# Spreading the expert lists over the partitions by products of the shifted lists, and more filler products, in a decoder layer with routed experts

## What was changed

The two marks for each pair become one mark (`row_no` equal to the row number), made for all eight pairs by one instruction in bf16. The lists themselves are spread by eight products of a broadcast column of `same_expert` with the shifted lists, issued behind the product that makes `idx_f`. The marks are counted by two bf16 products with ones. All sums are read at once, behind the first two `expert_in`. The numbers of fillers change: 15 to 18, 12 to 17, and 1 + 2 around the counting in place of 2, these into another bank. GpSimd makes the bf16 ones.

```diff
@@ -594,7 +594,8 @@
         row_no = bv_sb[:, 0:P]
         first_half = bv_sb[:, P:P + 1]
         idx_f, again, keep, spare = (bv_sb[:, P + 8 * r:P + 8 * (r + 1)] for r in range(1, 5))
-        marks = [attn[:, :], attn_t[:, :, :].rearrange("p k n -> p (k n)")]
+        marks = o_region[:, 1536:2048].bitcast(BF16).rearrange("p (i n) -> p i n", i=E // 2)
+        ones_b = attn[:, 0:P // 2].bitcast(BF16)
         unused = o_region[:, 0:1024].rearrange("p (i n) -> p i n", i=E // 2)
         mix = o_region[:, 1024:2048].rearrange("p (i n) -> p i n", i=E // 2)
         y_sum = [rest[:, D * r:D * (r + 1)] for r in range(2)]
@@ -1003,6 +1004,8 @@
             pool.wait_ge(same_ready, 1)
             pool.affine_select(out=chunks_before, in_=same_expert, compare_op=ALU.is_gt, fill=0.0, base=0,
                                pattern=[[1, P]], channel_multiplier=-1).then_inc(const_ready, 1)
+            pool.wait_ge(g_full, NG)
+            pool.memset(attn[:, 0:P // 2], BF16_ONES).then_inc(const_ready, 1)
 
             pool.wait_ge(picked, 2)
             pool.wait_ge(affin_stored, 16)
@@ -1462,26 +1465,22 @@
             dve.wait_ge(const_ready, 15)
 
 
-            def mark(i):
-                if i >= 2:
-
-                    dve.wait_ge(pair_sums, i - 1)
-                link(dve.tensor_scalar(marks[i % 2][:, 0:P], ident[:, :], idx_f[:, i:i + 1], None, ALU.mult))
-                dve.tensor_scalar(marks[i % 2][:, P:2 * P], row_no, idx_f[:, i:i + 1], None,
-                                  ALU.is_equal).then_inc(marked, 1)
-
-            def read_sums(q):
-                four = slice(4 * q, 4 * q + 4)
-                dve.wait_ge(pair_sums, 4 * q + 4)
-                sums = ps[q][:, :, :].rearrange("p a b -> p (a b)").rearrange("p (i n) -> p i n", i=4)
-                link(dve.tensor_tensor(mix[:, four, 0:CAP], sums[:, :, 0:CAP],
-                                       idx_f[:, four].unsqueeze(2).broadcast_to((P, 4, CAP)), ALU.is_equal))
-                dve.scalar_tensor_tensor(out=unused[:, four, :], in0=sums[:, :, P:2 * P], scalar=0.0,
-                                         in1=row_no.unsqueeze(1).broadcast_to((P, 4, P)), op0=ALU.is_equal,
+            def mark_tokens():
+
+                dve.tensor_tensor(marks, row_no.unsqueeze(1).broadcast_to((P, E // 2, P)),
+                                  idx_f.unsqueeze(2).broadcast_to((P, E // 2, P)), ALU.is_equal).then_inc(marked, 1)
+
+            def read_sums():
+                dve.wait_ge(pair_sums, 2)
+                link(dve.tensor_tensor(mix[:, :, 0:CAP], ps[0][:, 0, :].rearrange("p (i n) -> p i n", n=CAP),
+                                       idx_f.unsqueeze(2).broadcast_to((P, E // 2, CAP)), ALU.is_equal))
+                counts_of = ps[1][:, :, :].rearrange("p a b -> p (a b)").rearrange("p (i n) -> p i n", n=P)
+                dve.scalar_tensor_tensor(out=unused, in0=counts_of, scalar=0.0,
+                                         in1=row_no.unsqueeze(1).broadcast_to((P, E // 2, P)), op0=ALU.is_equal,
                                          op1=ALU.mult).then_inc(sums_read, 1)
 
             def place_rows():
-                dve.wait_ge(sums_read, 2)
+                dve.wait_ge(sums_read, 1)
                 link(dve.reduce_sum(again, mix[:, :, 0:CAP], AX_X))
                 link(dve.reduce_max(spare, unused, AX_X))
                 link(dve.tensor_scalar(again, again, first_half, None, ALU.subtract))
@@ -1521,18 +1520,12 @@
                     dve.wait_ge(merged, i - 1)
                 dve.tensor_tensor(y_sum[i % 2], g[:, 0:D], b2_sb[i], ALU.add).then_inc(g_free, 1)
 
-            for i in range(4):
-                mark(i)
+            mark_tokens()
             expert_in(0)
             expert_in(1)
-            mark(4)
-            mark(5)
-            read_sums(0)
+            read_sums()
             hidden(0)
-            mark(6)
-            mark(7)
             expert_in(2)
-            read_sums(1)
             hidden(1)
             place_rows()
             for i in range(E // 2):
@@ -1610,11 +1603,11 @@
                                    stop=end or (kind == "self" and i >= BPT * j), skip_group_check=off > 0)
                 mm.then_inc(pv_done, 1)
 
-            def keep_busy(n):
+            def keep_busy(n, bank=ps[0][:, 0, 0:D]):
 
 
                 for _ in range(n):
-                    pe.matmul(ps[0][:, 0, 0:D], ident[:, :], xbo_sb[:, :], start=True, stop=True)
+                    pe.matmul(bank, ident[:, :], xbo_sb[:, :], start=True, stop=True)
 
             pe.wait_ge(const_ready, 5)
             for step in PLAN:
@@ -1740,7 +1733,7 @@
             pe.transpose(g[:, 0:P], affin_r[:, 0:P], ident[:, :])
             pe.transpose(g[:, P:2 * P], affin_r[:, P:2 * P], ident[:, :]).then_inc(g_full, 1)
 
-            keep_busy(15)
+            keep_busy(18)
             g = tail_bank(pe, "best_t")
             pe.wait_ge(router_pe, 5 + SINK_ITERS)
             pe.transpose(g[0:CAP, 0:P], best_v, ident[:, :]).then_inc(g_full, 1)
@@ -1767,10 +1760,16 @@
             pe.wait_ge(router_pe, 7 + SINK_ITERS)
             pe.matmul(g[:, 0:2], same_expert, counts, start=True, stop=True)
             pe.matmul(g[:, 2:4], chunks_before, counts, start=True, stop=True).then_inc(g_full, 1)
-            keep_busy(12)
+            keep_busy(17)
             g = tail_bank(pe, "tops")
             pe.wait_ge(router_pe, 8 + SINK_ITERS)
             pe.matmul(g[0:CAP, 0:E], shifted[0][:, CAP:2 * CAP], same_expert[:, 0:E], start=True, stop=True).then_inc(g_full, 1)
+
+            pe.wait_ge(exp_done, 2 * len(QUADS))
+            for i in range(E // 2):
+                mm = pe.matmul(ps[0][:, 0, CAP * i:CAP * (i + 1)], same_expert[:, 2 * i:2 * i + 1].broadcast_to((P, P)),
+                               shifted[0][:, CAP:2 * CAP], start=True, stop=True)
+            mm.then_inc(pair_sums, 1)
 
 
             def expert_in(i):
@@ -1800,7 +1799,7 @@
 
                     pe.wait_ge(gelu_done, i - 1)
                 else:
-                    pe.wait_ge(sums_read, i + 1)
+                    pe.wait_ge(sums_read, 1)
                 pt = ps[i % 2][:, :, :].rearrange("p a b -> p (a b)")
                 for f in range(8):
                     mm = pe.transpose(pt[:, f * P:(f + 1) * P], h_sb[i % 2][:, f * P:(f + 1) * P], ident[:, :])
@@ -1819,10 +1818,13 @@
                                        start=(f == 0), stop=(f == 7))
                 mm.then_inc(g_full, 1)
 
-            def pair_sum(i):
-                pe.wait_ge(marked, i + 1)
-                pe.matmul(ps[i // 4][:, i % 4 // 2, i % 2 * 2 * P:(i % 2 + 1) * 2 * P], ones[:, :], marks[i % 2],
-                          start=True, stop=True).then_inc(pair_sums, 1)
+            def count_marks():
+                pe.wait_ge(const_ready, 17)
+                pe.wait_ge(marked, 1)
+                for half_of in range(2):
+                    mm = pe.matmul(ps[1][:, half_of, :], ones_b, marks[:, 4 * half_of:4 * half_of + 4, :],
+                                   start=True, stop=True)
+                mm.then_inc(pair_sums, 1)
 
             def merge(i):
                 pe.wait_ge(mixed, i + 1)
@@ -1834,18 +1836,14 @@
                     pe.wait_ge(y_ready, i)
                 pe.matmul(po[:, 0:D], mix[:, i, :], y_sum[i % 2], start=True, stop=True).then_inc(merged, 1)
 
-            keep_busy(2)
-            pe.wait_ge(exp_done, 2 * len(QUADS))
-            for i in range(4):
-                pair_sum(i)
+            pe.wait_ge(o_free, len(evacs))
+            keep_busy(1, po[:, 0:D])
+            count_marks()
+            keep_busy(2, po[:, 0:D])
             expert_in(0)
             expert_in(1)
             hidden(0)
-            pair_sum(4)
-            pair_sum(5)
             expert_in(2)
-            pair_sum(6)
-            pair_sum(7)
             hidden(1)
             turn_hidden(0)
             for i in range(E // 2):
```

## The program it belongs to

```python
affinity = _sinkhorn(affinity_logits)            # 6 iterations, (1, 16, 2048)
gates, idx = jax.lax.top_k(affinity, CAP)        # CAP = 64 here
expert_in = jnp.take_along_axis(x[:, None, :, :], idx[..., None], axis=2)
h = jax.nn.gelu(jnp.einsum('becd,edf->becf', expert_in, w1) + b1[None, :, None, :])
expert_out = jnp.einsum('becf,efd->becd', h, w2) + b2[None, :, None, :]
out = jnp.zeros_like(x)
out = out.at[jnp.arange(b)[:, None, None], idx].add(gates[..., None] * expert_out)
```

## Baseline

| | before |
|---|---|
| time, median of 3 runs | 1194.92 us (1191.08 to 1196.68) |
| the profiled execution's own time | 1202.16 us |
| its span in the trace | 1200.4 us |
| PE busy | 1110.4 us, 93% |
| DVE busy | 874.8 us, 73% |
| ACT busy | 708.1 us, 59% |
| POOL busy | 153.7 us, 13% |

### Its profile

How to read it: one execution, slowest core, us unless ns; L and a number is a source line. 1 busy time by engine, 2 the same in 40 slices (tenths; PEclk the granted TensorE clock), 3 DMA queues, 4 the chain that set the end, 5 groups by cost and what they waited for, 6 DMA issues and landing times.

```text
span 1200.4 us, 30294 instructions
## 1 busy us (share of the span) xinstructions
PE 1110.4 (93%) x12556; PEld 519.3 (43%) x12556; DVE 874.8 (73%) x2062; ACT 708.1 (59%) x792; POOL 153.7 (13%) x260
## 2 busy tenths in 40 slices
PE   4677998999999999999999999999999999788797
PEld 2342442332333333444555455555454442566354
DVE  5888458378878888898888888788888980477431
ACT  0005648787767877667866787677775789110011
POOL 3005243212101111000001000010001000101322
PEclk8886899999999999999999999999999999998899
DMA  4141268511111000104122201111111000195794
GB/s 169 31 129 46 80 110 120 134 45 46 33 35 57 16 15 1 51 21 138 30 94 70 91 13 30 51 47 30 30 29 54 16 16 2 42 365 119 214 353 106
DMA packets 85080, 92.32 MB, mean 77 GB/s; under 512 B 20448, under 2 KB 77472, under 8 KB 84944
## 3 DMA queue, kind: packets, MB, share of 16 engines
q1 hardware_dynamic: 78568, 81.35, 24.2%
q10 hardware_dynamic: 4584, 6.88, 1.8%
q0 software_dynamic: 1792, 2.16, 1.0%
HBM read 74.73 MB, written 15.63 MB: 75 GB/s over the span
## 4 chain that ended last, share of the span: by engine, by line
PE 80%; DVE 11%; issue 3%; ACT 3%; POOL 1%; another core or an unknown queue 1%; DMA 0%; SPq 0%; DVEq 0%; ACTq 0%
PE po L1608 24%; PE g L1702 16%; PE scores L1584 14%; PE scores L1588 6%; PE g L1687 3%; ACT probs L1050 3%; PE g L1817 2%; PE g L1793 2%; PE g L1660 2%; PE g L1651 2%; PE g L1677 1%; PE g L1693 1%; PE scores L1617 1%; POOL probs L979 1%; PE g L1670 1%
## 5 line engine op out<-in xcount | busy, mean ns | idle before, releaser
L1050 ACT ACTIVATE probs<-scores 128x1024 f32<-128x1024 f32 (+2 forms) x736 | 676.7, 967 | 297.4 <-PE scores L1588 160.8
L1294 DVE TENSOR_REDUCE mx<-g 128x1 f32<-128x400 f32 (+1 forms) x1024 | 527.2, 568 | 73.3 <-PE g L1702 63.2
L1702 PE MATMUL g<-cross_region,even_region 96*32 96x400 bf16 (+1 forms) x4096 | 306.2, 336 | 0.2
L1584 PE MATMUL scores<-even_region,cross_region 99*32 99x512 bf16 (+1 forms) x3264 | 251.9, 379 | 4.4 <-ACT probs L1050 4.4
L1608 PE MATMUL po<-probs,cross_region 128*32 128x512 f32 (+1 forms) x1664 | 223.2, 593 | 0.8 <-ACT probs L1050 0.8
L1702 PEld LDWEIGHTS g<-cross_region,even_region 96*32 96x32 bf16 x4096 | 118.7, 95 | 179.5 <-DVE mx L1294 74.1
L1608 PE MATMUL po<-probs,self_region 128*32 128x512 f32 (+3 forms) x1280 | 155.1, 559 | 8.7 <-POOL probs L979 8.0
L1584 PEld LDWEIGHTS scores<-even_region,cross_region 99*32 99x32 bf16 (+1 forms) x3264 | 96.0, 96 | 104.5 <-issue 47.3
L1588 PE MATMUL scores<-self_region 36*128 36x512 bf16 (+3 forms) x640 | 107.0, 361 | 7.7 <-ACT probs L1050 7.1
L947 POOL TENSOR_TENSOR rstd<-mv,half 128x1 f32<-128x1 f32 x48 | 27.2, 566 | 586.7 <-DVE mv L1135 586.4
L979 POOL TENSOR_SCALAR_AFFINE_SELECT probs<-probs 128x256 f32<-128x256 f32 x128 | 61.9, 491 | 263.4 <-ACT probs L1050 262.7
(11 more groups left out here) (270 smaller groups left out, 878.4 us busy)
## 6 DMA issues: line engine op xcount, KB each, us to landing
cross_region<-in_w SPq DMA_DIRECT2D x16, 1024.0 KB, 12.1
even_region<-xq_d SPq DMA_DIRECT2D x192, 64.0 KB, 2.3
self_region<-in_w ACTq DMA_DIRECT2D x6, 1024.0 KB, 8.7
self_region<-in_w SPq DMA_DIRECT2D x6, 1024.0 KB, 13.3
cross_region<-xk_d SPq DMA_DIRECT2D x24, 200.1 KB, 10.2
xb<-in_x SPq DMA_DIRECT2D x32, 128.0 KB, 3.0
xb<-x_d SPq DMA_DIRECT2D x32, 128.0 KB, 2.4
probs<-in_w SPq DMA_DIRECT2D x4, 1024.0 KB, 13.0
```

The source lines that it names most:

```text
L1050: act.activation(probs[0:rows, s % 4, :, off:], ps[s % 2][0:rows, :, off:], ACT.Exp, scale=LSCALE if QUADS[n][0] == "self" else 1.0).then_ ...
L1294: dve.reduce_max(mx[:, k % 2, b, h, c:c + 1], g[:, 0:n_keys], AX_X).then_inc(g_free, 1)
L1584: mm = pe.matmul(ps[s % 2][c:c + n_keys, a, :], k_cross[0:NS * DH + 3, h, i * P + c:i * P + c + n_keys], rhs, start=True, stop=True)
L1702: mm = pe.matmul(g[q:q + 32, 0:n_keys], q_max[k % 2][0:NS * DH, h, b * P + q:b * P + q + 32], k_cross[0:NS * DH, 4 * (k % 4) + h, start:st ...
```

## Expected

It took the tail as a serial VectorE-TensorE chain until the experts' loop, where TensorE is always busy. Savings of 1 + 2 + 0.5 + 4 = 7.5 us lead from 1194.92 to about 1187.4 us, range 1179.5 to 1194.5 us.

## Timing with the edit

Run time stayed within half a per cent, down by 0.23%.

The changed kernel takes 1190.78 us (median of 20 runs, 1186.96 to 1195.06), the kernel before 1193.57 us (median of 20 runs, 1191.08 to 1196.71). The ratio is 0.9977, with a 95% interval of 0.9966 to 0.9988: faster by 2.8 us, or by 1.4 to 4.1 us with the interval. The forecast was 7.5 us. The profiled execution of the kernel before, on whose rows the forecast stands, took 1202.16 us, more than any of these 20 runs; its trace holds two waits that no other trace of this case has, as the first experiment shows.

The account below looks back on a forecast made before the run.

Parts of the forecast that it names:

- the term that counted 4 us of two waits of 3.09 and 4.51 us: After the third expert's rows are copied: two unknown waits may go or move as the sums are read earlier; 4 us counted.
- Fillers ahead of the limit product: Between candidate and limit product: three more fillers ahead keep the clock up; 1 us counted, not 2.7, as VectorE is busy.
- Marks between the first and the second pair: Between first and second expert, 1.27 us of pair products on the chain: with marks on VectorE, the gap shrinks 2 us.
- Marks ahead of the first pair: Before the first expert, 1.22 us of pair products: about 0.5 us gained, since the DMA's gathered rows must still land.
- What is saved ahead of the loop reaches the end: Experts' steady loop: TensorE is busy 57.00 of 57.00 us, so a microsecond saved ahead should reach the end whole.
- The way to the other side: Ahead of the gather list: clock falls, 17 fillers take 10.8 us, list about 3 us late, end near 1201 us; slower 0.08.

Follow-up runs that it names:

- the first experiment: Kernel before, no edit, profiled a second time: 1194.16 us (10 runs), ratio 1.0005 (0.9991 to 1.0018).
- the first trace before: Profiled execution of the unaltered kernel before, on whose rows the forecast stands: 1202.16 us.

## Looking back

### Why the prediction was wrong

The measured gain is 2.8 us (1.4 to 4.1 us) where 7.5 us were forecast. The step that failed is the term that counted 4 us of two waits of 3.09 and 4.51 us, which the trace of the kernel before shows behind the copy of the third pair's rows and puts down to something unknown. They belonged to that one execution. It took 1202.16 us, when the slowest of the 3 runs on hand was at 1196.68 us. In a second trace of the unaltered kernel the way from the second hidden products to the third is 5.70 us, exactly as after the change, in place of 14.79 us; there was nothing to win. It is 5.70 us in every one of the ten other traces. Without this term the forecast would have been 3.5 us, inside the measured interval.

What the change did win came from two places, by the second trace of the kernel before and the first of the kernel after. A higher TensorE clock brought the first hidden products 2.0 us forward, and 2.2 us of mark products and their waits went from between the first and the second. Here "the tail" is the stretch from VectorE's copy of the affinities to the end, and "the list" the start of the cast that makes the gather list. The other steps of the forecast:

- Fillers ahead of the limit product, 1 us forecast: right in kind, a little small. Three more fillers ahead of the transposed bests cut TensorE's idle time from 1.55 to 0.26 us, the clock over the next fillers is 1.00 in place of a mean of 0.70, these take 6.74 us in place of 9.57 us, and the list comes 1.7 us earlier (29.47 against 31.20 us behind the copy). As forecast, other work of VectorE caps what arrives: its copy of the limits now follows its own searches at once, where it had waited 1.23 us for TensorE in the first trace before. The Trainium skill ("TensorE: Matmul & The Clock Gate", Part 1: The HAM clock gate) has the clock halved unless recent activity holds it up. The trace agrees: over the fillers' slow stretches it shows 0.50, the lower level, and 1.00 where they run at full pace.
- Marks between the first and the second pair, 2 us forecast: right. From the first hidden products to the second it was 6.20 us and is 3.96 us, 2.24 us less; in all, 6.20 to 6.95 us in the four traces with the old marks and 3.95 to 4.02 us in the seven with the new.
- Marks ahead of the first pair, 0.5 us forecast: near in size, by luck. From the list to the first hidden products it was 5.71 us and is 5.44 us, but the old marks with only the fillers changed show 5.44 us too, and the new marks with 12 fillers ahead of the list in place of 17 show 6.27 us. So the fillers ahead of the list save this time and the marks alone lose some. The reason given for a small gain holds: TensorE waits there for gathered rows, those of the second pair, which land 4.90 us behind the list.
- What is saved ahead of the loop reaches the end: right in the traces. The tail is 117.9 us before and 113.0 us after, 4.9 us less; 4.2 us of it arise ahead of the loop, the rest in it. Loading hardly any of the weights that stream in during the loop left the changed kernel at a ratio of 0.9976 to the kernel before (0.9977 with all weights), so this transfer takes nothing back.
- The way to the other side, in which the clock falls all the same and 17 fillers hold up the list by about 3 us: this occurs. In a second trace of the changed kernel they took 10.37 us in place of 7.58 us, the list came 2.8 us late and the tail was 115.9 us; in the other five traces with 17 fillers it did not happen. It did not turn the result.

With only the fillers changed the tail was shorter by 1.9 us, and the runs gave a ratio of 0.9996 (0.9979 to 1.0013). With only the marks changed it was shorter by 3.7 us, of which 1.4 us arose ahead of the list, where this kernel works as before; the runs gave 0.9994 (0.9981 to 1.0008), which allows up to 2.3 us. By the runs neither part is told from nothing.

One thing stays open: the traces show 4.9 us, the runs 2.8 us. The fastest of 20 runs of each kernel differ by 4.1 us (1191.08 and 1186.96 us), the slowest by 1.7 us (1196.71 and 1195.06 us), as if some executions of the changed kernel lost a few us. The overrun of the fillers is such a loss; one in six would explain 0.5 us (2.8/6), and how often it occurs in the timed runs is not known. With 12 fillers in place of 17, which leaves next to nothing of the overrun but lengthens the tail by 0.9 us, the ratio was 0.9981 (0.9969 to 0.9992), no better. The rest may be chance: the copy that starts the tail comes anywhere within 6 us from one execution to the next, and a second measurement of the changed kernel, 0.9971 (0.9955 to 0.9988), allows up to 5.4 us. None of this was shown.

### What to carry to other kernels

Before a wait in a trace is counted as a gain, compare the profiled execution's own time with the timed runs: this one lay 5.5 us above the slowest of them, and the two waits that nothing in the program explained belonged to it alone. Take a second trace, and measure stages from a common instruction behind the noisy part; here that resolved 2 us where a dozen timed runs did not. Even so, one trace's stage can hold a chance of its own: of the 3.7 us with only the marks changed, 1.4 us came from fillers that ran less slowly in that execution. Fillers have a price either way. The 17 here fill 7.58 of 7.98 us and cost 2.8 us in the one trace in which the clock fell; 12 cost 0.9 us in the products behind them. The runs do not tell the two numbers apart.

### What the runs showed of the hardware

- A pause of 1.54 to 1.56 us ahead of the transposed bests, behind a stretch of dense products, was followed by a lowered clock each time it occurred (four of four traces: the next 15 fillers in 8.01 to 9.57 us); with 0.25 to 0.26 us none of seven traces shows it (6.74 us in all). But pauses of 1.20 and 0.61 us further on were followed by a clock of 0.50 in one execution of the kernel and of 1.00 in another. The Trainium skill ("TensorE: Matmul & The Clock Gate", Part 1: The HAM clock gate) says that the number of slow products at the start of a kernel varies between runs of the same kernel. Here the like was seen late in a kernel, 34 filler products taking 7.58 us in one execution and 10.37 us in another.
- Nearly the same work ahead of VectorE's copy of the affinities ended between 1071.76 and 1077.80 us. Two executions of the same kernel with tails of 113.1 and 113.0 us differed by 3.8 us in time, all of it there.
- What held VectorE and ScalarE until 1127 us in the first trace before, when TensorE's products ahead of them end at 1120.57 us by its records, is not known. It was in one of the four traces with the old order of the marks and in no other.
